# The recurrence stage rearranged: mixing from a stacked fp32r operand, the scan's scalings on VectorE, acceptances and norms on ScalarE

## What was changed

The five mixes take one operand each, w2s and stack, of 98 rows in fp32r: the high half of w2 against the high and the low half of a, the low half of w2 against the high half of a, and the maa row (high and low) against ones. Fifteen DMA transfers arrange w2s once, and ScalarE arranges stack for each pair. The matmuls with the first 128 columns of w1 and with the last 32 stand in two groups, behind levels 2 and 3, and the first mix stands behind the last level, in X0. The multiplications of K and of both halves of R, the sums xf + xn and the product of R and K are on VectorE, whole tensors at a time. The masked acceptances of levels 0 to 4 are one instruction each; those of levels 5 and 6 are block copies on ScalarE. Levels alternate between two PSUM tensors, and D is kept at two places. K has two buffers. Wv is centred by head once, so y has mean zero per head; the norm of y is a square on ScalarE, one reduction and one scaling on VectorE; gamma and beta are applied channel-major by ScalarE behind the transpose, then the gate. The gate's projection becomes channel-major, as r's. The norm of x is one step ahead and its scaling is on ScalarE. The weight sums of the feed-forward network are in four parts a pair, not two. The loop over pairs is written out (11 steps) where it was a loop of five with steps before and behind.

```diff
-        PFa = ctx.enter_context(nc.psum_tensor("PFa", [P, 2 * C], F32))
-        PFb = ctx.enter_context(nc.psum_tensor("PFb", [P, 2 * C], F32))
-        L = ctx.enter_context(nc.psum_tensor("L", [P, 2 * NC, 2, HALF], F32))
-        Mi = ctx.enter_context(nc.psum_tensor("Mi", [P, 2 * C], F32))
+        X0 = ctx.enter_context(nc.psum_tensor("X0", [P, 2 * C], F32))
+        X1 = ctx.enter_context(nc.psum_tensor("X1", [P, 2 * C], F32))
+        X2 = ctx.enter_context(nc.psum_tensor("X2", [P, 2 * C], F32))
+        L = ctx.enter_context(nc.psum_tensor("L", [P, 2 * C], F32))
...
+        w2_pieces = ((PY[:, :, :].rearrange("p k t -> p (k t)"), half["v"][0], half["r"][0], 0, 2),
+                     (y[:, :, :].rearrange("p b c -> p (b c)"), half["v"][1], half["r"][1], 2, 4),
+                     (S[:, :, :].rearrange("p k t -> p (k t)"), half["g"][0], half["g"][1], 4, 5))
+        stage = {"k": A_flat, "r": K_flat, "v": A_flat, "g": K_flat, "o": A_flat}
...
-                def up(r, i):
-
-                    pool.wait_ge(level_done, 14 * r + 2 * i + 2)
-                    if i == 0:
-                        pool.wait_ge(decay_ready, r + 1)
-                    else:
-                        pool.wait_ge(D_up, 6 * r + i)
-                        pool.wait_ge(K_up, 6 * r + i)
-                    left = tokens(K[:, :], i, 0)
-                    pool.tensor_tensor(left, left, wide(level_D(i, 1).unsqueeze(2), left.shape), ALU.mult).then_inc(K_up, 1)
-                    if i > 0:
-                        pool.wait_ge(R_up, 6 * r + i)
-                    raise_R(pool, i, 0, R_up)
-
-                def xf_sum(p, j):
-
-                    pool.wait_ge(mix_ready, 5 * NC * p + NC * (j + 1))
-                    out = xf[(j + 1) % 2]
-                    pool.tensor_tensor(eights(out), eights(out), xn_now(), ALU.add).then_inc(xf_ready, 1)
-
...
+                    if p == 0:
+                        pool.wait_ge(w2_hi, 3)
+                        pool.wait_ge(w2_lo, 3)
+                        for _, high, low, j0, j1 in w2_pieces:
+                            for at, src in ((0, high), (D_MIX, high), (2 * D_MIX, low)):
+                                pool.dma_start(w2s[at:at + D_MIX, j0:j1, :].rearrange("d j c -> d (j c)"),
+                                             src[0:D_MIX, :, :].rearrange("d k t -> d (k t)")[:, 0:C * (j1 - j0)]).then_inc(w2_stacked, 16)
+                            for at, src in ((3 * D_MIX, high), (3 * D_MIX + 1, low)):
+                                pool.dma_start(w2s[at:at + 1, j0:j1, :].rearrange("d j c -> d (j c)"),
+                                             src[D_MIX:D_MIX + 1, :, :].rearrange("d k t -> d (k t)")[:, 0:C * (j1 - j0)]).then_inc(w2_stacked, 16)
...
+                def stack_rows(j, at, src):
+
+                    act.activation(stack[at:at + D_MIX, j, :], src[D_MIX * j:D_MIX * j + D_MIX, :], ACT.Copy).then_inc(stacked, 1)
+
+                def stack_inputs(p):
+
+                    act.wait_ge(a_done, p + 1)
+                    if p > 0:
+                        act.wait_ge(m_done, 5 * p)
+                        act.wait_ge(g_stacked, 3 * p)
+                    act.activation(a4[:, :], X1[:, 0:2 * T], ACT.Tanh).then_inc(a_tanh, 1)
+                    act.wait_ge(a_tanh, 2 * p + 1)
+                    act.activation(ah[:, :], a4[:, :], ACT.Copy).then_inc(a_hi, 1)
+                    stack_rows(0, 0, a4)
+                    stack_rows(0, 2 * D_MIX, a4)
+                    act.wait_ge(a_lo, p + 1)
+                    stack_rows(0, D_MIX, al.bitcast(F32))
+                    for j in range(1, 4):
+                        stack_rows(j, 0, a4)
+                        stack_rows(j, 2 * D_MIX, a4)
+                        stack_rows(j, D_MIX, al.bitcast(F32))
+
+                def stack_last(p):
+
+                    act.wait_ge(a1_done, p + 1)
+                    act.wait_ge(stacked, 12 * (p + 1))
+                    act.activation(a4[0:D_MIX, :], X1[0:D_MIX, C:C + 2 * T], ACT.Tanh).then_inc(a_tanh, 1)
+                    act.wait_ge(a_tanh, 2 * (p + 1))
+                    for at in (0, 2 * D_MIX):
+                        act.activation(stack[at:at + D_MIX, 4, :], a4[0:D_MIX, :], ACT.Copy).then_inc(g_stacked, 1)
...
+                def accept_wide(r, i):
+
+                    act.wait_ge(level_done, STEPS * r + i + 1)
+                    if i == 5:
+                        act.wait_ge(A_part, 5 * (r + 1))
+                    m = LEVELS[i]
+                    for left in range(0, T, 2 * m):
+                        rows = slice(left, left + m)
+                        out = A[rows, :, :, :, left + m:left + 2 * m].rearrange("p b k a m -> p (b k a) m")
+                        got = level_ps(i)[rows, :, :, :, left // 2:left // 2 + m].rearrange("p b k a m -> p (b k a) m")
+                        act.activation(out, got, ACT.Copy).then_inc(A_wide, 1)
+
...
-                    ps = (Mi, PFa, Mi, PFa, PFa)[j]
+                    at = (0, 1, 2, 4, 3)[j]
                     for k in range(NC):
-                        if j < 4:
-                            w, x = w2a[D_MIX * j:D_MIX * j + D_MIX, P * k:P * k + P], a4[D_MIX * j:D_MIX * j + D_MIX, :]
-                        else:
-                            w, x = w2b[:, P * k:P * k + P], a1[:, :]
-                        mm = pe.matmul(ps[:, 2 * T * k:2 * T * (k + 1)], w, x, start=True, stop=True)
+                        mm = pe.matmul(ps[:, 2 * T * k:2 * T * (k + 1)], w2s[:, at, P * k:P * k + P], stack[:, at, :], start=True, stop=True)
                     mm.then_inc(m_done, 1)
...
+                    ps = level_ps(i)
                     for b in range(2):
-                        if i > 0 or reached(r, 1):
-                            pe.wait_ge(A_part, 14 * r + 2 * i - 1 + b)
                         for k in range(NC):
                             g = 2 * k + b
-                            mm = pe.matmul(L[:, NC * b + k, :, :].rearrange("p a t -> p (a t)"), K[:, T * g:T * g + T],
+                            mm = pe.matmul(ps[:, b, k, :, :].rearrange("p a t -> p (a t)"), K[:, r % 2, T * g:T * g + T],
                                            tokens(R[:, g, :, :].rearrange("p a t -> p (a t)"), i, 1), start=True, stop=True)
-                        mm.then_inc(level_done, 1)
...
-                                                 xx[:, k, :], ALU.add, ALU.mult).then_inc(mix_ready, 1)
+                    ps = (X0, X0, X0, X1, X1)[j]
+                    dve.tensor_tensor(xf[(j + 1) % 2][:, :, :].rearrange("p k t -> p (k t)"), ps[:, :],
+                                      xx[:, :, :].rearrange("p k t -> p (k t)"), ALU.mult).then_inc(mix_ready, 1)
+
+                def xf_sum(p, j):
+
+                    dve.wait_ge(mix_ready, 5 * p + j + 1)
+                    out = xf[(j + 1) % 2]
+                    dve.tensor_tensor(eights(out), eights(out), xn_now(), ALU.add).then_inc(xf_ready, 1)
...
+                    dve.wait_ge(level_done, STEPS * r + i + 1)
                     if i == 0:
-                        if reached(q, 1):
-                            dve.wait_ge(y_done, q)
-                    dve.wait_ge(level_done, 14 * q + 2 * i + 1)
-                    absorb(i)
-                    accept(q, i, 0)
-                    dve.wait_ge(level_done, 14 * q + 2 * i + 2)
-                    if i < 6:
-                        if i == 0:
-                            dve.wait_ge(decay_ready, q + 1)
-                            dve.wait_ge(rk_ready, 2 * (q + 1))
-                        else:
-                            dve.wait_ge(R_up_odd, 6 * q + i)
-                            dve.wait_ge(D_up, 6 * q + i)
-                        raise_R(dve, i, 1, R_up_odd)
-                        n = 2 * NC * T >> (i + 1)
-                        dve.tensor_tensor(D[:, D_at[i + 1]:D_at[i + 1] + n], level_D(i, 0), level_D(i, 1), ALU.mult).then_inc(D_up, 1)
+                        dve.wait_ge(decay_ready, r + 1)
+                        dve.wait_ge(rk_ready, r + 1)
                     else:
-                        absorb(7)
-                    accept(q, i, 1)
+                        dve.wait_ge(R_up, 12 * r + 2 * i)
+                        dve.wait_ge(D_up, 5 * r + i)
+                        dve.wait_ge(K_up, 6 * r + i)
+                    for par in range(2):
+                        right = R_head(par).rearrange("p g (n two m) -> p g n two m", two=2, m=LEVELS[i])[:, :, :, 1, :]
+                        decay = level_D(i, 0)[N * par:N * par + N, :].rearrange("p (g n) -> p g n", g=2 * NC)
+                        dve.tensor_tensor(right, right, wide(decay.unsqueeze(3), right.shape), ALU.mult).then_inc(R_up, 1)
+                    left = tokens(K[:, r % 2, :], i, 0)
+                    dve.tensor_tensor(left, left, wide(level_D(i, 1).unsqueeze(2), left.shape), ALU.mult).then_inc(K_up, 1)
+                    if i < 5:
```

(156 more changed lines are left out.)

639 lines of the change are left out of this document (325 added, 314 removed).

## What the kernel has to compute

```python
xx = jnp.concatenate([zeros, x[:, :-1]], axis=1) - x
a = jnp.tanh((x + xx * maa_x) @ w1).reshape(B, T, 5, 32)
m = jnp.einsum('btfd,fdc->fbtc', a, w2)          # five mixes
xw, xk, xv, xr, xg = (x + xx * (maa_n + m_n) for each n)
r, k, v = xr @ W_r.T, xk @ W_k.T, xv @ W_v.T;  g = silu(xg @ W_g.T)
w = time_decay + jnp.tanh(xw @ wd1) @ wd2;  decay = exp(-exp(w))
# per head of 64: y_t = r_t (S + u k_t v_t);  S = decay_t S + k_t v_t
yn = (y - mean) * rsqrt(var + EPS) * ln_gamma + ln_beta      # per head
x = x + (yn * g) @ W_o.T
```

## Where the time went without the edit

| what | value |
|---|---|
| median of three runs | 1331.91 us |
| the profiled execution | 1333.27 us, span 1331.5 us |
| TensorE busy | 1040.7 us (78%) |
| VectorE busy | 891.6 us (67%) |
| ScalarE busy | 413.7 us (31%) |
| GpSimd busy | 428.0 us (32%) |
| last write of the recurrence (L874, eighth time) | starts at 790.7 us |

### One profiled run, no edit

How to read it: one execution, slowest core, us unless ns; L and a number is a source line. 1 busy time by engine, 2 the same in 40 slices (tenths; PEclk the granted TensorE clock), 3 DMA queues, 4 the chain that set the end, 5 groups by cost and what they waited for, 6 DMA issues and landing times. The chain is left out here.

```text
span 1331.5 us, 17658 instructions
## 1 busy us (share of the span) xinstructions
PE 1040.7 (78%) x6690; PEld 810.2 (61%) x6706; DVE 891.6 (67%) x1395; ACT 413.7 (31%) x500; POOL 428.0 (32%) x352
## 2 busy tenths in 40 slices
PE   2677888988879889788776625999999972488886
PEld 1466767767667677675665525777877751244442
DVE  4636787588786886869664334767777764577773
ACT  1322021220312113112020003444444431488884
POOL 0405553454634645445442310000000000344441
PEclk9588988979989899898996566999999986699998
DMA  6101011001110011100000006222222101222221
GB/s 205 69 20 60 0 32 48 32 7 41 32 47 0 32 47 32 47 0 16 32 1 32 0 16 240 65 80 95 95 95 95 64 33 48 75 72 71 72 64 40
DMA packets 34891, 71.62 MB, mean 54 GB/s; under 512 B 5812, under 2 KB 6836, under 8 KB 33816
## 3 DMA queue, kind: packets, MB, share of 16 engines
q1 hardware_dynamic: 33752, 66.74, 15.0%
q0 software_dynamic: 1088, 4.19, 0.9%
HBM read 58.30 MB, written 12.58 MB: 53 GB/s over the span
## 5 line engine op out<-in xcount | busy, mean ns | idle before, releaser
L540 PE MATMUL L<-R,K 128*128 128x128 f32 x896 | 137.5, 313 | 68.6 <-POOL R L231 60.1
L540 PEld LDWEIGHTS L<-R,K 128*128 128x128 f32 x896 | 124.7, 220 | 82.1 <-POOL R L231 37.3
L313 POOL TENSOR_TENSOR xf<-xf,xnT 128x1024 f32<-128x1024 f32 x40 | 102.2, 2557 | 117.3 <-DVE xf L723 117.3
L738 DVE COPY_PREDICATED A<-masks,L 128x512 f32<-128x512 int32 x112 | 98.6, 880 | 56.4 <-issue 53.1
L304 POOL TENSOR_TENSOR K<-K,D 128x512 f32<-128x512 f32 x48 | 72.0, 1500 | 167.6 <-PE L L540 145.0
L1051 POOL TENSOR_TENSOR rsd<-ved,cmhalf 128x2 f32<-128x2 f32 x8 | 5.6, 697 | 251.2 <-DVE ved L1316 251.2
L1623 PE MATMUL Hp<-wq,xqT 128*128 128x512 bf16 x241 | 65.2, 392 | 11.6 <-ACT xqT L1576 7.3
L1292 DVE TENSOR_SCALAR E<-Sc,upper 128x2048 f32<-128x2048 f32 x16 | 37.6, 2349 | 52.0 <-PE Sc L1163 51.7
L231 POOL TENSOR_TENSOR R<-R,D 64x512 f32<-64x512 f32 x48 | 66.9, 1394 | 0.0
L1631 PE MATMUL O<-wq,hqT 128*128 128x512 bf16 x255 | 60.2, 391 | 4.3 <-ACT hqT L1581 4.3
L1677 DVE TENSOR_REDUCE s<-gc 128x1 f32<-128x2048 f32 x16 | 36.6, 2286 | 32.4 <-ACT gc L1588 32.4
(11 more groups left out here) (265 smaller groups left out, 3014.5 us busy)
## 6 DMA issues: line engine op xcount, KB each, us to landing
wch<-in_wff SPq DMA_DIRECT2D x16, 512.0 KB, 3.9
cwch<-in_wff SPq DMA_DIRECT2D x8, 1024.0 KB, 7.3
xt<-in_x SPq DMA_DIRECT2D x8, 512.0 KB, 4.8
xr<-in_x SPq DMA_DIRECT2D x8, 512.0 KB, 3.3
out<-xr SPq DMA_DIRECT2D x8, 512.0 KB, 4.3
cxt<-out SPq DMA_DIRECT2D x8, 512.0 KB, 4.0
ct<-in_ctx SPq DMA_DIRECT2D x8, 512.0 KB, 5.2
cxr<-out SPq DMA_DIRECT2D x8, 512.0 KB, 6.9
```

The costliest lines, as they stand in the source:

```text
L313: pool.tensor_tensor(eights(out), eights(out), xn_now(), ALU.add).then_inc(xf_ready, 1)
L540: mm = pe.matmul(L[:, NC * b + k, :, :].rearrange("p a t -> p (a t)"), K[:, T * g:T * g + T], tokens(R[:, g, :, :].rearrange("p a t -> p ( ...
L738: dve.copy_predicated(out, mask, got).then_inc(A_part, 1)
```

## A guess before measuring

The recurrence stage was taken as the bound, with TensorE fuller but waiting for GpSimd and VectorE. 1331.9 - 96 (eight steps) - 6 (tail, last norm) + 10 (start) = 1240 us; range 1195 to 1288 us, 8 times in 10.

## Measured

The edit saved 5.5% of the run time.

The kernel takes 1256.7 us after the change (median of four runs, 1249.96 to 1266.42) against 1330.7 us before: ratio 0.9449, 95% interval 0.9383 to 0.9515. That is 74.0 us less.

The account below looks back on a forecast made before the run.

Parts of the forecast that it names:

- 6 us in the tail: Tail and last norm behind the eight steps: forecast to gain 6 us more, beside 96 us from the steps.
- forecast gain of 12 us a step: Full step of the recurrence pipeline: forecast to fall by 12 us to about 71 us.
- VectorE takes over K, the x sums and R times K in exchange, and part of the gain is lost on its queue: Recurrence step: these passes add about 11 us to VectorE, which stays near 55 us busy; its queue loses part of the gain.
- The scan's scalings on VectorE: Scan levels of the recurrence: multiplications leave GpSimd, saving some 4 us a step over seven levels.
- levels that come 4.5 us apart: Scan: 2.05 us of TensorE, R and K products and 0.4 us hand-overs give 4.5 us a level, against 5 or 6.
- The fp32r mixing: Five mixes a step: cheaper matmuls save about 7 us; 2 us return to gate product, wd copy and ACT stacking.
- The norm of y: Output norm without bn_stats, centring, gamma, beta on VectorE: frees about 8 us there and most of TensorE's 4.3 us wait a step.
- The start, 10 us lost: Start of the kernel: mixing waits for 15 stacking transfers and the centring of Wv, giving back about 10 us.
- The count of steps: Whole recurrence: the 12 us gain of a step was counted for eight steps, giving 96 us.

## Afterwards

### Why the prediction came out as it did

The forecast was 1240 us, from a full step 12 us shorter, eight times, less 6 us in the tail and 10 us lost at the start; the kernel takes 1256.7 us, inside the range of 1195 to 1288 us. The forecast gain of 12 us a step was nearly met (12.4 us from 85.4 us at a clock of 0.92 to 73.0 us at 0.95, 10.6 us as the mean of the five full steps); this is in part luck, as a gain forecast for the norm is hardly there and one that was counted as a loss is.

**The main cause.** The gain comes in the largest part from taking elementwise work off GpSimd, and about half of that part was not expected to gain at all. With only the sums xf + xn and the product of R and K put back on GpSimd the kernel took 1292.3 us, 35.6 us of the 74.0; with only the scan's K and the even half of R put back 1290.3 us, 33.6 us; with both 1311.7 us, 55.0 us. Two things make it. One is GpSimd's queue: with the sums back GpSimd took 2.2 to 3.1 us for a sum that takes VectorE 1.22 us, and in its in-order queue the sum of mix k stood behind the power of the output norm (2.91 us), so that VectorE waited 6.25 us for what came of it, and TensorE 4.66 us for VectorE after that. Behind this wait TensorE ran its next matmuls of 512 columns 0.43 us apart, later 0.24 us; a full step grew from 73.0 to 81.85 us, of which 4.4 us is TensorE busy longer with the same work, at a mean granted clock of 0.90 against 0.95. The Trainium skill, GPSIMD Engine Reference, "Elementwise — side-by-side cycle accounting", gives a tensor_tensor add of 2048 fp32 as 1.96 times slower on GpSimd; the traces here show 1.8 to 2.5 times at 1024. The other is that the two engines slow each other, which follows.

**"VectorE takes over K, the x sums and R times K in exchange, and part of the gain is lost on its queue": this step failed.** It counted the passes as a cost on VectorE and did not count what GpSimd had cost. VectorE was forecast near 55 us busy in a step, which is not what the forecast's own terms give (63.2 less 8 for the norm and 11 more for the passes are 66 us). It was 52.6 us, down from 65.5, although the passes came over. The largest reason is that its own instructions had been slowed by GpSimd, like for like by some 15 us in a step: five passes of 1024 columns took 2.3 to 3.4 us beside GpSimd's sums and its product of R and K, where such passes take 1.22 us now. With K and the even half of R back on GpSimd, VectorE had twelve instructions less in a step and was 1.8 us busier. A D product of 32 columns took 0.96 us with GpSimd at work beside it and 0.18 us without. The Trainium skill, SBUF — State Buffer, "Who interferes with whom", says that a VectorE instruction with two SBUF inputs contends with a GpSimd instruction that reads SBUF; the two durations agree with it. How much of the kernel's time is this slowing and how much GpSimd's queue was not taken apart.

**The scan's scalings on VectorE, 4 us a step forecast.** With K and the even half of R alone put back on GpSimd a full step grew from about 73.0 to 76.2 us: 3.1 us, the right mechanism and a size a little too large. Its reason, levels that come 4.5 us apart, did not come: they start 5.3 us apart, 5.8 us before the change and 5.8 us with these products put back. TensorE waits as long for R as before the change, 64.9 us against 60.1 us, but with the products put back it waits 92.3 us, and the two tail steps take 16.1 us more.

**The fp32r mixing, 7 us less 2 us a step.** With the mixing matmuls alone in fp32 a full step took 78.5 us, 5.4 us more, and the kernel 1280.8 us, 24.1 us more. The size is right while GpSimd is out of the way; the error is that the forecast added the parts. With GpSimd's work back the same fp32 matmuls cost nothing that shows in a full step (82.2 us without, 81.9 us with them, at clocks of 0.92 and 0.96) and 9.5 us in all. They shortened a wait of TensorE before the product of mix v from 4.50 to 2.91 us, and less of v's product behind it ran at the lower clock (eight matmuls 0.43 us apart, eleven without them); the clock of the whole step was the higher one. How the cover divides between the waits and the clock was not taken apart. So the mixing is worth 24.1 or 9.5 us and GpSimd's work 55.0 or 40.5 us, by which is taken back first; GpSimd's part is the larger either way. The parts taken back alone sum to more than the whole.

**The norm of y, most of 4.3 us a step and the tail.** The wait did stand in the trace before (34.0 us in all) and did go, but not by the shorter chain alone. With bn_stats, centring, gamma and beta back on VectorE the kernel took 1257.8 us, no measurable change, and a full step 75.1 us, 2 us more, at a lower clock (0.93 against 0.95; 73.58 us at 0.95). TensorE's wait for y outside the tail did not come back with them. That the reordered products of v and the gate, which now stand where TensorE waited, cover the chain fits this, and was not tried by itself.

**The start, 10 us lost.** The first mixing matmul came at 43.3 us instead of 31.1 us, so the place and the size are about right, though the first pair's last write still came 8.6 us earlier than before. The fifteen transfers named as a reason were not the last to end that wait: the last was ScalarE's stacking, which stood behind the split of Wv, and that had waited 9.60 us for VectorE to centre Wv. The transfers were close behind as a limit: the last was issued at 38.1 us, and each took 2.0 to 4.3 us to land.

**The count of steps: the term that was too large.** Eight full gains of 12 us and 6 us for the tail were assumed, less 10 us at the start, 92 us in all. The two profiled executions are 78.6 us apart. The two tail steps, where pairs are no longer mixed, shrank by 6.9 and 10.8 us, 17.7 us where 30 were forecast (two steps and the 6 us). The five full steps shrank by 53.0 us where 60 were forecast: three by 12.0 to 12.8 us, two, at clocks of 0.87 and 0.89, by 7.6 and 8.2 us. The other way, the first pair's last write came 8.6 us earlier, where 2 were forecast, and behind the recurrence 0.7 us are lost.

What is behind the 9.4 us that stay when mixing and GpSimd's work are both back (1321.3 us against 1330.7 us) was not taken apart: the norm, ScalarE's acceptances, the alternating PSUM buffers and the written-out loop are in it.

### What to carry to other kernels

Before giving GpSimd an elementwise pass because it is idle, look at what stands ahead of the pass in its queue and at who waits for it two hand-offs later; a pass of 1.2 us on a busier VectorE was cheaper than one of 2.2 to 3.1 us on an idle GpSimd, and it stopped slowing VectorE's own instructions. When several parts of a step are shortened together, take each back alone and then in pairs: here 24.1 and 55.0 us came back alone, and 64.6 us together. A wait that keeps its length while its owner changes (60.1 us, then 64.9 us) does not say that the move gave nothing, as other work around it has moved too: with the products put back the same wait came to 92.3 us and the kernel took 33.6 us longer.

### What the runs showed that was not expected

The same full step of the changed kernel, with the same instructions, took 78.27 us at a mean granted clock of 0.87 (a mix of its two levels, 1.2 and 2.4 GHz) and 72.65 us at 0.95, one behind the other in one execution. The time was lost in one stretch: from 240.67 to 248.67 us the granted clock was 0.50, and y = A V took 7.06 us where it took 3.76 us in a faster step.

```profile
239.50 7.06 PE L682 MATMUL X<-V,A 128*128 128x64 f32 x32 [0.30 <-issue]
...
390.79 3.76 PE L682 MATMUL X<-V,A 128*128 128x64 f32 x32 [0.30 <-issue]
```

TensorE had waited for R just before the last level in both, 3.67 us in the slow step and 3.66 us in the fast one (before 234.59 and 386.59 us), so the length of that wait does not tell the two apart. With the norm of y on VectorE the step in the same place ran at 0.95 and took 73.58 us, although that kernel does more. Two such steps cost some 10 us. The changed kernel's four runs, from 1250 to 1266 us, had mean clocks of 0.888 and 0.870 at the two ends, so the clock can explain their spread, and it can hide a difference of 2 us a step in a single trace. What makes the clock fall in one execution and not in the next stays open.
